# An index list in two parts: 46 full tiles from the first half of the tokens, then the rest

## What was changed

The list is formed in two parts. The first takes only full tiles of 128 tokens from quarters 0 and 1, at most `NA` = 46 of them, the number that any routing of that half must fill; tokens of the half that are left over go with quarters 2 and 3 into the second part of `NB` = 92 tiles. The gathers of the first part read only the table of the first half, and they start when that part of the list is there and that half is written. The first 48 tiles are gathered into the buffer of the normalised tokens (`XN`), each to a place of its own; the expert sums move from `XN` to `BIG`, w2 the other way. On TensorE the routing of quarters 2 and 3, and all transposes of w1, stand ahead of the first tile's transposes and product. Transposed groups now go through one PSUM bank where there were two, padding rows of a tile read different zero rows, and 48 tiles, where there were 24, are unrolled ahead of the loop.

```diff
+QA = 2
+NA = -(-(2 * QA * QB * T - E * (SLOT - 1)) // SLOT)
+NB = NT - NA
+UNROLLED = 4 * UNROLL
...
-        w2_sb = BIG[:, 0:E * FF].rearrange("p (e f) -> p e f", e=E)
+        esum = BIG[:, 0:E * FF]
...
-        esum = XN[:].rearrange("p b c -> p (b c)")
+        w2_sb = XN[:].rearrange("p b c -> p (b c)").rearrange("p (e f) -> p e f", e=E)
...
-        PT = (P[4], P[5])
+        PT = P[4]
...
+            def clear(m, lo, hi):
+
+                sp.wait_ge(ring_mm, W1_AT[m] + 1)
+                sp.dma_start(esum[:, lo * FF:hi * FF],
+                             bass.AP(table.tensor, 0, [[0, 128], [1, (hi - lo) * FF]])).then_inc(esum_zero, 16)
+
+            for g in range(QA):
+                write_table(g)
             sp.wait_ge(zero_out, 32)
...
+            clear(7, 8, 16)
+            clear(11, 0, 4)
+            clear(13, 4, 6)
+            clear(15, 6, 8)
+            for g in range(QA, NQ):
+                write_table(g)
+            sp.wait_ge(g_transposed, EARLY_GROUPS)
             sp.dma_start(w2_sb, w2.rearrange("e d f -> d e f")).then_inc(w2_in, 16)
...
+            def gather(n, g):
+                pool.indirect_dma_start(
+                    out=row_of(n), out_offset=None, in_=table[0:(QA * QB + 1) * TROW, :] if n < NA else table[:, :],
+                    in_offset=bass.IndirectOffsetOnAxis(ap=idx[:, n:n + 1], axis=0),
+                ).then_inc(gathered[g if g < EARLY_GROUPS else (g - EARLY_GROUPS) % GSLOTS], 16)
+
             pool.wait_ge(idx_ready, 1)
-            pool.wait_ge(table_out, 2 * NQ * 16)
+            pool.wait_ge(table_out[0], 2 * QA * 16)
             pool.wait_ge(zero_out, 32)
             for g, (first, count) in enumerate(GROUPS):
...
+                if g >= EARLY_GROUPS:
+                    pool.wait_ge(g_transposed, g - (GSLOTS if g >= EARLY_GROUPS + GSLOTS else EARLY_GROUPS) + 1)
+                for n in range(first, first + count):
+                    if n == QA * QB:
+                        pool.wait_ge(table_out[1], 2 * (NQ - QA) * 16)
+                    if n == NA:
+                        pool.wait_ge(idx_ready, 2)
+                    gather(n, g)
...
             for q in range(3):
                 quarter_logits(q)
             ranks(0)
             quarter_logits(3)
             ranks(1)
-            for m in range(0, 6):
+            totals(1, 2 * QA)
+            for m in range(0, 4):
                 w1_transposes(m)
             pe.wait_ge(match_ok, 1)
             bit_transposes(0)
             matches(0)
+            tile_base(1)
+            for m in range(4, 7):
+                w1_transposes(m)
             picks(0)
             pick_transposes(0)
...
             bit_transposes(1)
             matches(1)
+            tile_experts(1, NA)
             picks(1)
             pick_transposes(1)
...
+            for m in range(7, 10):
+                w1_transposes(m)
+            codes(1, P[4], HBA, 2 * QA, 0)
+            for m in range(10, E):
+                w1_transposes(m)
+
+
+            ranks(2)
             bit_transposes(2)
             matches(2)
...
+            picks(2)
+            pick_transposes(2)
+            ranks(3)
             bit_transposes(3)
...
             matches(3)
...
+            totals(2, NCHUNK)
+            tile_base(2)
             picks(3)
             pick_transposes(3)
...
+            tile_experts(2, NB)
+            codes(2, P[7], HBB, NCHUNK, 4 * QA)
             pe.wait_ge(ring_read, W1_AT[E - 1] + 1)
...
-            keep_warm(P[2], 11)
             transposes_of(0)
-            for g in range(FIRST // GG):
...
+            for n in range(UNROLLED):
+                if n % GG == 0:
+                    transposes_of(n // GG + 1)
+                expert_of(n)
...
+            top2(1, more_stats(3))
...
+            places(0)
+            tile_counts(1)
+            low_onehots(0, 0)
+            low_onehots(0, 1)
+            first_list()
+            shift(2)
+            places(1)
+            places_in_list(2 * QA, ALU.is_ge)
+            low_onehots(1, 0)
+            low_onehots(1, 1)
+            for c in range(2 * QA):
+                tile_onehots(HBA, c)
+            dve.wait_ge(ends_ready, 1)
+            experts_of_tiles(1, 0, NA)
+            placed(0)
+            placed(1)
+            index_list(1, P[4], 0, NA)
+            shift(3)
+
+
+            top2(2, nothing)
+            counts(2)
...
+            top2(3, between)
+            counts(3)
...
+            places(3)
+            placed(2)
+            low_onehots(3, 0)
...
+            tile_counts(2)
+            low_onehots(3, 1)
+            second_list()
+            places_in_list(NCHUNK, ALU.is_lt)
+            dve.wait_ge(code_mm, 1)
+            for c in range(NCHUNK):
+                tile_onehots(HBB, c)
+            experts_of_tiles(2, NA, NB)
+            placed(3)
+            index_list(2, P[7], NA, NB)
...
+            for n in range(16):
+                add_tile(n)
```

More of the change, by code:

```diff
@@ L60 @@
 BITS = 8
-assert NT % GG == 0 and UNROLL % GBUF == 0 and NT <= 256
+assert NT % GG == 0 and UNROLL % GBUF == 0 and NT <= 256 and NA <= UNROLLED
 def groups():
@@ L70 @@
 GROUPS = groups()
-FULL = NT // GG - 1
+EARLY_GROUPS = UNROLLED // GG
 SPLIT = 112
@@ L196, in build @@
         VTb = carve(NCHUNK, 128, dt=BF16)
-        HBx = carve(NCHUNK, NT + 2, dt=BF16)
-        rows = [G[:, n] for n in range(GBUF // 2)] + [arena[:, at + n * D:at + (n + 1) * D] for n in range(GBUF // 2)]
-        assert GBUF // 2 * D <= NCHUNK * 128
+        HBx = carve(2 * NCHUNK * NB, dt=BF16)
+        HBA = HBx[:, 0:4 * QA * NA].rearrange("p (k c n) -> p k c n", k=2, c=2 * QA)
+        HBB = HBx.rearrange("p (k c n) -> p k c n", k=2, c=NCHUNK)
+        rows = [G[:, n] for n in range(GBUF - NCHUNK)] + [arena[:, at + n * D:at + (n + 1) * D] for n in range(NCHUNK)]
         cntP = carve(NCHUNK, dt=BF16)
@@ L202, in build @@
         Rlo = carve(NCHUNK)
-        Rhi = carve(NCHUNK)
-        Rtile = carve(NCHUNK)
+        RhiX = carve(2, NCHUNK)
+        RX = carve(2, NCHUNK)
         tiles_i = carve(2, dt=I32)
         tilesb = carve(2, dt=BF16)
+        tiles_f = carve(2)
+        begin, taken, left = carve(1), carve(1), carve(1)
         tend = carve(1)
@@ L297, in build @@
         hank_ready = sem("hank_ready")
-        table_out = sem("table_out")
+        table_out = [sem(f"table_out{n}") for n in range(2)]
         zero_out = sem("zero_out")
@@ L365, in build @@
         eid_ready = sem("eid_ready")
-        gathered = [sem(f"gathered{n}") for n in range(GSLOTS)]
+        gathered = [sem(f"gathered{n}") for n in range(EARLY_GROUPS)]
         g_transposed = sem("g_transposed")
@@ L389, in build, with row_of @@
         W1_FIRST = 12
-        RT_AT = (5, 8)
+        RT_AT = (23, 26)
         in_parts = list(range(3, E, 2))
         def expert_bank(n):
-            return P[n % 4] if n < UNROLL else XP[(n - UNROLL) % len(XP)]
+            return XP[n % len(XP)]
+        def row_of(n):
+            return XN[:, n] if n < UNROLLED else rows[(n - UNROLLED) % GBUF]
         def hankel(q):
@@ L461, in _, with write_table @@
             tv = table[TROW:, :].rearrange("(b t) d -> t b d", t=TROW)[0:T]
-            for g in range(NQ):
+            def write_table(g):
                 sp.wait_ge(xn2_act, g + 1)
@@ L661, in ranks @@
             def ranks(q):
-                bank = PK[q % 2]
+                bank = PK[q]
                 both = bank[0:T, :].rearrange("p (k n) -> p k n", k=2)
[L665 to L670, removed]
                 pe.wait_ge(mask_ready, q + 1)
@@ L675, in ranks @@
                 mm.then_inc(count_mm, 1)
+                if q >= 2:
+                    pe.wait_ge(rank_read, q)
+                    pe.wait_ge(bitsT_ready, q)
                 nc.tensor.matmul(bank[0:T, :], trib[0:T, 0:T], mask[0:T, q].unsqueeze(1).to_broadcast([T, 2, QW]),
-                                 start=(q == 0), stop=False)
+                                 start=True, stop=False)
+                for c in range(2 * q):
+                    nc.tensor.matmul(bank[0:T, :], spread(c, T), samef[:].unsqueeze(1).to_broadcast([128, 4, 128]),
+                                     start=False, stop=False)
                 pe.wait_ge(count_ready, q + 1)
@@ L807, in _, with totals, tile_base, tile_experts @@
             pe.wait_ge(pool_const, 4)
+            def totals(nth, chunks):
+                for c in range(chunks):
+                    mm = nc.tensor.matmul(total_at, samef[:], cntP[:, c:c + 1], start=(c == 0), stop=(c == chunks - 1))
+                mm.then_inc(total_mm, 1)
+            def tile_base(nth):
+                pe.wait_ge(tiles_ready, nth)
+                nc.tensor.matmul(base_at, befe[:], tilesb[:, nth - 1:nth], start=True, stop=True).then_inc(tile_base_mm, 1)
+            def tile_experts(nth, n):
+                pe.wait_ge(ends_ready, nth)
```

(220 more changed lines are left out.)

179 lines of the change are left out of this document (60 added, 119 removed).

## The program it belongs to

```python
x = layernorm(h).reshape(-1, D)                       # 7872 tokens, D = 128
gate_logits = x @ gate_weight.T                       # E = 16 experts
top_vals, top_idx = jax.lax.top_k(gate_logits, 2)
routing_w = jax.nn.softmax(top_vals, axis=-1)
mask = any(top_idx == expert)                         # token x expert
h = silu(einsum('td,efd->tef', x, w1))                # F = 512
counts = sum(mask, axis=0)
h_mean = einsum('tef,te->ef', h, mask) / maximum(counts, 1)
y_mean = einsum('ef,edf->ed', h_mean, w2)
out = einsum('tk,tkd->td', routing_w, y_mean[top_idx])
```

## Baseline

| what | value |
| --- | --- |
| median of three runs | 457.1 us (456.79 to 457.17) |
| the profiled execution | 455.26 us, its span 453.5 us |
| mean granted TensorE clock | 0.936 |
| PE busy / DVE / ACT / POOL | 388.1 / 305.4 / 225.6 / 206.2 us |
| chain that ended last, by engine | issue 34%, POOL 29%, PE 23%, DVE 7%, ACT 3%, DMA 3% |
| DMA | 43.59 MB, mean 96 GB/s |

### Its profile

One profiled execution on the slowest core, in us unless ns is written; L12 is line 12 of the kernel. 1 busy time (PEld: TensorE's weight loads), 2 busy tenths in 40 slices (PEclk: granted clock), 3 DMA queues, 4 the chain that ended last, 5 costly groups with the idle time before them and its releaser, 6 DMA issues.

```text
span 453.5 us, 6918 instructions
## 1 busy us (share of the span) xinstructions
PE 388.1 (86%) x1918; PEld 264.4 (58%) x1919; DVE 305.4 (67%) x792; ACT 225.6 (50%) x416; POOL 206.2 (45%) x230
## 2 busy tenths in 40 slices
PE   8999999999669989876785999878888888888991
PEld 7888888888569979753463544333333333333471
DVE  3498878878949798958843665556554655455992
ACT  3433554554423336667643666556555655546210
POOL 2001201111240029994037777777777777760700
PEclk9999999999869989978668899999999999989996
DMA  6302824413303293303669322221221122171058
GB/s 168 107 1 71 211 83 119 124 56 89 89 2 90 60 292 87 106 9 90 212 268 350 118 56 55 54 52 52 52 52 53 52 52 52 52 46 7 0 132 225
DMA packets 52509, 43.59 MB, mean 96 GB/s; under 512 B 20438, under 2 KB 45732, under 8 KB 52228
## 3 DMA queue, kind: packets, MB, share of 16 engines
q1 hardware_dynamic: 47924, 34.11, 25.9%
q0 software_dynamic: 4416, 9.05, 9.3%
q10 hardware_dynamic: 144, 0.13, 0.1%
HBM read 34.86 MB, written 8.42 MB: 95 GB/s over the span
## 4 chain that ended last, share of the span: by engine, by line
issue 34%; POOL 29%; PE 23%; DVE 7%; ACT 3%; DMA 3%; POOLq 0%; DVEq 0%; ACTq 0%
POOL arena L565 23%; PE P L884 6%; PE P L800 6%; DMA arena<-table,arena 3%; DVE H L1596 2%; POOL rs L512 2%; PE P L932 2%; POOL XN L543 1%; POOL arena L540 1%; PE P L629 1%; PE P L612 1%; PE P L863 1%; PE P L669 1%; PE P L719 1%; DVE arena L1343 1%
## 5 line engine op out<-in xcount | busy, mean ns | idle before, releaser
L565 POOL DMA_INDIRECT arena<-table,arena x138 | 131.5, 953 | 65.4 <-issue 41.4
L1554 DVE TENSOR_TENSOR XN<-XN,P 128x512 f32 x138 | 94.9, 687 | 78.7 <-ACT P L1158 62.2
L884 PE MATMUL P<-w1T,arena 128*128 x276 | 131.4, 613 | 0.0
L1158 ACT ACTIVATE P<-P 128x512 f32<-128x512 f32 x138 | 80.3, 582 | 45.5 <-PE P L884 45.5
L884 PEld LDWEIGHTS P<-w1T,arena 128*128 128x128 f32 x276 | 49.9, 195 | 47.0 <-issue 46.7
L512 POOL TENSOR_TENSOR rs<-ve,mhalf 123x4 f32<-123x4 f32 x16 | 17.9, 1117 | 107.0 <-DVE ve L1212 107.0
L973 ACT ACTIVATE arena<-P 128x492 f32<-128x492 f32 x48 | 27.8, 582 | 50.2 <-PE P L594 50.1
L863 PEld LDWEIGHTS P<-ident,arena 128*128 128x128 f32 x138 | 15.4, 144 | 61.3 <-DMA arena<-table,arena 38.1
L863 PE MATMUL P<-ident,arena 128*128 128x128 f32 x138 | 25.3, 291 | 27.9 <-DMA arena<-table,arena 27.2
L594 PE MATMUL P<-xh,wh 128*128 128x498 f32 x144 | 42.0, 400 | 0.0
L594 PE MATMUL P<-xh,wl 128*128 128x498 f32 x144 | 40.5, 390 | 0.0
(11 more groups left out here) (226 smaller groups left out, 569.8 us busy)
## 6 DMA issues: line engine op xcount, KB each, us to landing
arena<-kpad SPq DMA_DIRECT2D x16, 492.0 KB, 4.0
XN<-table SPq DMA_DIRECT2D x2, 2048.0 KB, 9.0
BIG<-in_L_ffn_w SPq DMA_DIRECT2D x1, 4096.0 KB, 15.6
arena<-in_x SPq DMA_DIRECT2D x16, 224.0 KB
table<-XN SPq DMA_DIRECT2D x4, 896.0 KB
out<-H SPq DMA_DIRECT2D x8, 448.0 KB
arena<-table,arena POOLq DMA_INDIRECT x138, 2.5
arena<-in_L_tok_kernel SPq DMA_DIRECT2D x3, 192.0 KB, 4.0
```

What stands on the lines that cost most here:

```text
L565: pool.indirect_dma_start(out=rows[slot * GG + j], out_offset=None, in_=table[:, :], in_offset=bass.IndirectOffsetOnAxis(ap=idx[:, n:n + 1 ...
L884: nc.tensor.matmul(bank[:, :], stat, w1T[:, bass.ds(e * FF, FF)], start=True, stop=True).then_inc(expert_mm, 1)
L1158: nc.scalar.activation(bank[:, :], bank[:, :], ACT.Silu).then_inc(silu_done, 1)
L1554: v.tensor_tensor(at, at, bank[:, :], ALU.add).then_inc(esum_step, 1)
```

## Timing with the edit

Change in run time: -2.5%.

The changed kernel takes 445.85 us as the median of five executions, four of which lie between 444.53 and 446.56, against 456.94 us before: a ratio of 0.9754, with a 95% interval of 0.9729 to 0.9778. It is 2.5% faster.

The account below looks back on a forecast made before the run. It took GpSimd's issue of 138 gathers as the bound: after a 7 us stall at tile 60 the gathers end near 391, not 405. With the same tail that gains 14 us, giving 443 us, range 436 to 451.

Parts of the forecast that it names:

- The bound and the first list: GpSimd's issue of 138 gathers, 1.25 us each, bounds the kernel; the first half's index list is ready at about 211 us.
- The wait at tile 60: GpSimd reaches tile 60's gather at 286 but stalls some 7 us, until TensorE transposes the tile twelve places earlier.
- the first product: TensorE's first product, only after all routing, was estimated at about 245 us, hardly before the 246.85 of the kernel before.
- the way from the first product to the release of tile 60's gather: TensorE's work from 245 to about 293.5: 48.5 us, from 45 tiles, a slow start and the routing weights.
- The slow first group and the routing weights: Within the 48.5 us on TensorE: 2.5 for the slow start, some 2 for the routing weights' transposes and products.
- The chosen pace of 0.97 us a tile: TensorE works off already gathered tiles at 2.90 us for a group of three, 0.97 us a tile, for 45 tiles.
- The tail: What follows the last gather was claimed to stay the same as in the kernel before.
- The sum: Gathers ending near 391 in place of near 405, with the same tail, give a gain of 14 us.
- The other side: Second half's routing holds the first product until 262, tile 60's gather until 310: about 460 us; slower overall had chance 0.08.

## Looking back

### Why the prediction was right in its direction and its range, and where its sizes were off

**The main cause.** Before, GpSimd issued 138 gathers at 1.25 us each from the moment the list was complete, and waited only 0.3 us in all for a buffer to come free; its issue set the end. The change lets it begin on the first half while the second is routed: the first gather comes at 210.53 us in place of 232.87. Without that early start, all else of the change in place, the kernel took 464.71 us, slower than the kernel before; with it, 445.85. So the early start is worth some 18 to 19 us, of which the rest of the change, above all the later end of the routing, takes back some 7. But the end is not set by when GpSimd starts: with the gathers started 10 us later the kernel took 443.64 us, and with the first product made 7.8 us later it took 454.68. It is set by when TensorE, which does its first product only behind all routing, has emptied the buffers that the gather of tile 60 needs. Of the 22.34 us by which GpSimd starts earlier, 6.56 are left at its last gather.

**The bound and the first list: right.** The prediction held the gathers to be the limit at 1.25 us each and put the first list at 211; the first gather came at 210.53, and behind the wait 78 gathers took 97.84 us (301.77 to 399.61) where 97.5 were forecast.

**The wait at tile 60: right in kind, too small.** The prediction saw that from tile 60 on a gather waits for the transposes of the tile twelve places earlier, and gave the wait 7 us; it was 12.57. Two terms of the sum are behind that.

The first is the first product, put at 245 and measured at 248.93. The estimate of 245 had no terms of its own. Of the work that it called interleaved with the first half in the kernel before, the 16 one-hot products stood behind all routing there too (229.94 to 231.96). And it doesn't name the load of TensorE's registers behind which TensorE stands still for the last 2.39 us ahead of the first product. The second term is the way from the first product to the release of tile 60's gather, for which 48.5 us were allowed (the three parts that the prediction names add up to 48.15) and 52.84 were needed. The groups themselves ran at the forecast 2.90 us. The slow first group and the routing weights, with 2.5 and 2 us in the sum, took about that: the first group's products took 5.17 us at a granted clock of 0.53 (249 to 254), close to the lower level of 1.2 GHz, and a group's took 2.74 once the clock was at 1.00. What is missing shows in the changed kernel's timeline, at tiles 12, 24 and 36:

```profile
264.22 2.84 PE L888 MATMUL P<-w1T,arena 128*128 x6 [1.07 <-ACT arena L1187]
...
279.15 2.84 PE L888 MATMUL P<-w1T,arena 128*128 x6 [2.28 <-DVE BIG L1591]
...
292.53 2.84 PE L888 MATMUL P<-w1T,arena 128*128 x6 [1.07 <-DVE BIG L1591]
```

At each twelfth tile the program loads the next twelve expert numbers into TensorE's registers. The profile doesn't count a register load as work, so the timeline names something else as the releaser, but the traces hold the loads. Here are those of the changed kernel outside its loop, and the first two of the kernel before (duration in ns, shortest, median and longest, then the first and the last start in us):

```profile
L895 PEldq TENSOR_LOAD <-arena x5: 1480/2877/3057, 245.7 to 398.8; - x5
```

```profile
L898 PEldq TENSOR_LOAD <-arena x2: 2892/2994/3096, 238.5 to 259.2; - x2
```

The shortest loads six numbers; a load of twelve takes 2.87 us and more. While it runs TensorE finishes what was issued ahead of it, and then it stands still: for 1.07 us at tiles 12 and 36, and for 2.39 ahead of the first product, where the load began at 245.69 with three transposes ahead of it. In the kernel before the first load began at 238.5, while TensorE still had to wait for the first gathered tiles until 246.15, and so it cost nothing; in the changed kernel those tiles are there long before. At tile 24 the halt is 2.28 us, because the load could begin only at 276.03: the transposes of the routing weights stand ahead of it, and they had waited for VectorE, whose two multiplications and one addition of these weights, 1.22 us each, ended at 275.85.

The three halts of 1.07 us, which the sum put at nothing, are 3.2 of the 4.34 us; 0.8 more are the transposes of tiles 48 to 50 and the gather's start behind them (301.01 to 301.77). The chosen pace of 0.97 us a tile was read from groups between two loads. Together the two terms are 3.93 + 4.34 = 8.3 us, and the last gather ended at 399.6 where 391 was forecast.

**The tail: missed, in the other direction.** "The tail behind it is the same", from the last gather to the sums, was the step that failed outright. The tail became 2.58 us shorter, because the padding rows no longer all read row 0 of the table. With that one operand put back the kernel took 448.66 us, and its tail measured 13.62 us against 13.35 before and 10.77 with the change. The line stood in the diff, and the prediction passed over it.

**The sum.** 14 us were forecast and 11.1 measured (456.94 - 445.85). The gathers gave 6.56 us rather than 14, and the tail gave 2.58 that were not foreseen, in a pair of traces that differ by 9.0; the median times differ by 2 us more than this pair. The 14 were also read a little short: they set the end of the last gather, 391, against the start of the last gather before, 405.22, which ended at 406.16. That the total came within 3 us of the 443 forecast is in part luck: the last gather ended 8.6 us later than forecast, and the shorter tail, this reading and the 2 us between traces and medians made up for more than half of it.

**The other side.** The prediction's way to a slower kernel was a first product at 262, for about 460 us. It didn't come, but the way is real: with the first product at 256.75 the kernel took 454.68 us, within half a per cent of the one before.

### What to carry to other kernels

When work is pulled ahead of its consumer, ask how far it may run before a buffer stops it: the early start pays only until the buffers are full, and from then on the consumer's start sets the end, so it is the consumer's start that is worth moving next (no run here moved it earlier; the 12.57 us of the wait are about what it could give). Read a pace over a whole turn of the loop, with its register loads, and not between two of them; and where a wait goes away, look for what had been hidden under it. And read every operand of a diff: here a constant that became a column of row numbers gave a quarter of the gain.

### What the runs showed that was not expected

**128 reads of one row are slow.** A gather whose 128 indices all name one row of 512 bytes in HBM held the DMA engines busy for 0.81 of a stretch at 38 GB/s, where different rows took 0.14 at 42 GB/s, and a group landed after 5.39 us in place of 2.54. Why a repeated row is slow no row of these traces shows.

**VectorE stretches a gather's issue.** GpSimd's gathers take 0.95 us, but some take up to 1.88. The changed kernel's timeline at two of them:

```profile
220.94 1.22 DVE L1491 TENSOR_TENSOR arena<-iotb,arena 123x1024 bf16<-123x1024 bf16 x1
221.09 1.88 POOL L580 DMA_INDIRECT XN<-table,arena  x1 [0.30 <-issue]
...
272.16 1.22 DVE L1664 TENSOR_TENSOR arena<-BIG,arena 123x1024 f32<-123x1024 bf16 x1
272.49 1.70 POOL L580 DMA_INDIRECT XN<-table,arena  x1 [0.30 <-issue]
```

Each began inside a long operation of VectorE that reads two operands from SBUF, and ended 0.8 us after it: 222.97 against 222.16, and 274.19 against 273.38. So did the other three that began with 0.4 us or more of such an operation left (at 223.28, 233.88 and 236.65).
```profile
270.00 0.94 POOL L580 DMA_INDIRECT XN<-table,arena  x1 [0.30 <-issue]
270.02 1.23 DVE L1664 TENSOR_TENSOR arena<-BIG,arena 123x1024 f32<-123x1024 bf16 x1
```

Here the gather began first, and VectorE's operation inside it took its usual time, as did the gather. These lost times were no part of the gain or the loss: the 3.3 us that five gathers lost in this way ahead of tile 60 would otherwise have been waited there.

**Loading twelve registers takes TensorE 2.9 us.** In the changed kernel twelve numbers took 2.87 to 3.06 us and six took 1.48, which makes some 0.23 us for each further number, as an estimate from these two. In a stream of products 1.07 us of a load are left as a halt, and 2.39 where little work is ahead of it. No run left the loads out. The Trainium skill, "DMA: Bandwidth & Descriptors", section "Latency and other measured facts", gives a `tensor_load` a floor of about 600 ns; all loads here lie above it.
